# Top-2 answers added in the feature attention, switch answers in the scan's program; the scan's beginning spread over more engines

## The diff under test

The loading and adding of the answers leaves the two expert layers. A new class holds the answers; the next layer's program loads them behind its barrier and adds them. For the top-2 answers the sync engine's queue loads the first choice and ScalarE's the second, and VectorE does both additions: q = 0 to 2 each ahead of its statistics, q = 3 to 5 before the loop, q = 6 and 7 in the loop's rounds 1 and 2. For the switch answers VectorE adds q = 0 to 4 and GpSimd q = 5 to 7. In the scan's beginning the statistics now come in three parts (four tiles, four tiles, 24 tiles); the roots of the third part are a power of -0.5 on GpSimd; ScalarE loads its function tables ahead by a one-column activation, and takes Silu of the first convolution straight from the bank; the first step sizes are added and multiplied whole on VectorE instead of half there and half on GpSimd; second-batch work (`silu_xc(1)`, `project(1)`) and `keep_normed` 0 and 1 move into the loop; and TensorE gets four extra matmuls whose result nobody reads.

```diff
+class Answers:
+    def load(self, eng, k):
+        for q in range(B):
+            at = 1 + k * NT * P + q * S
+            eng.dma_start(self.rows[:, k, q * TPS:(q + 1) * TPS, :], self.y_rows[at:at + S, :].rearrange("(t p) d -> p t d", p=P)).then_inc(self.loaded[q], 16)
+
+    def add(self, chip, dve, chain, q):
+        dve.wait_ge(self.loaded[q], 16 * self.top)
+        for k in range(self.top):
+            for n in range(q * TPS, (q + 1) * TPS):
+                ins = dve.scalar_tensor_tensor(chip.x[:, n, :], self.rows[:, k, n, :], self.gates[:, k, n:n + 1], chip.x[:, n, :], ALU.mult, ALU.add)
+            chain.link(ins)
...
# block_experts and switch_blocks: the loads, ScalarE's scaling and VectorE's additions at the end are deleted
...
# feature_attention
             def _(sp):
+                answers.load(sp, 0)
                 experts.load(sp)
...
-                statistics(0)
...
-                for q in range(1, AHEAD):
+                for q in range(AHEAD):
+                    answers.add(chip, dve, c, q)
                     statistics(q)
+                for q in range(AHEAD, 6):
+                    answers.add(chip, dve, c, q)
...
                     if i < B:
                         shift(i)
+                    if i in (1, 2):
+                        answers.add(chip, dve, c, 5 + i)
...
             def _(act):
+                answers.load(act, 1)
...
# selective_scan, GpSimd
+                def add_answers(q):
+                    pool.wait_ge(answers.loaded[q], 16)
+                    chip.apart(pool)
+                    for n in range(q * TPS, (q + 1) * TPS):
+                        ins = pool.tensor_scalar(answers.rows[:, 0, n, :], answers.rows[:, 0, n, :], answers.gates[:, 0, n:n + 1], chip.zeros[:, 0:1], ALU.mult, ALU.add)
+                    c.link(ins)
+                    pool.tensor_tensor(tiles(q), tiles(q), answers.rows[:, 0, q * TPS:(q + 1) * TPS, :], ALU.add).then_inc(added, 1)
...
+                for q in POOL_ADDS:
+                    add_answers(q)
+                late_scales()
                 split_left(0)
                 split_last(0)
-                add_step(0, slice(1, CH))
-                weigh_step(0, slice(1, CH))
...
# selective_scan, ScalarE
-                deviations(0, FIRST, 0)
+                turn_to(ACT.Sqrt)
+                deviations(0)
                 rows_of(0)
                 act.wait_ge(zeroed, 1)
                 affine(0)
-                deviations(FIRST, NT, 1)
+                deviations(1)
                 rows_of(1)
-                for j in range(CH):
-                    take_conv(0, j)
-                silu_xc(0)
+                turn_to(ACT.Silu)
+                conv_to_silu(0)
                 affine(1)
+                turn_to(ACT.Exp)
                 take_bc(0)
+                act.wait_ge(cleared, 1)
+                split_first(0)
                 for j in range(CH):
                     take_dt(0, j)
                 exp_dt(0)
                 log_dt(0)
-                act.wait_ge(cleared, 1)
-                split_first(0)
                 split_mid(0)
-                for j in range(CH):
-                    take_conv(1, j)
-                silu_xc(1)
-                split_done(0)
+                turn_to(ACT.Exp)
                 act.wait_ge(held.a_ready, 2)
                 for m in range(NA):
                     decay(m)
-                keep_normed(0)
-                keep_normed(1)
+                split_done(0)
+                for j in range(CH):
+                    take_conv(1, j)
+                decay(NA)
+                take_c(0)
+                silu_xc(1)
                 for m in range(M):
                     q, n = divmod(m, N)
-                    decay(m + NA)
-                    if m in pool_no:
+                    if m:
+                        decay(m + NA)
+                    if m in pool_no and m:
                         take_c(m)
+                    if m in (9, 14):
+                        keep_normed((9, 14).index(m))
...
# selective_scan, VectorE
+                for k in range(len(PARTS)):
+                    statistics(k)
+                    gains(k)
                 dve.wait_ge(log_ready, 1)
-                dve.tensor_tensor(dt[0][:, 0, :], dt[0][:, 0, :], work[:, 0, :], ALU.add).then_inc(dt0_ready, 1)
+                dve.tensor_tensor(dt[0][:], dt[0][:], work[:], ALU.add).then_inc(dt_ready, 1)
...
-                dve.tensor_tensor(du[0][:, 0, :], dt[0][:, 0, :], xc[0][:, 0, :], ALU.mult).then_inc(du0_ready, 1)
+                dve.tensor_tensor(du[0][:], dt[0][:], xc[0][:], ALU.mult).then_inc(du_ready, 1)
...
# selective_scan, TensorE
+                keep_running(3)
                 turn(0)
...
                 turn(1)
+                keep_running(1)
                 project(0)
...
-                project(1)
-                for job in (("conv", 1, 0), ("conv", 1, 1)):
-                    bk.wait_read(pe, job, 0)
                 spread(0)
                 for m in range(M):
                     q, n = divmod(m, N)
                     spread(m + 1)
+                    if m == 0:
+                        project(1)
+                        for job in (("conv", 1, 0), ("conv", 1, 1)):
+                            bk.wait_read(pe, job, 0)
```

More of the change, by code:

```diff
@@ L604, in route @@
     picks = [chip.sb(ctx, f"{L}_pick{k}", [P, NT, E8]) for k in range(top or 0)]
-    pick_gates = chip.sb(ctx, f"{L}_pick_gates", [P, top, NT]) if top else None
+    if top and pick_gates is None:
+        pick_gates = chip.sb(ctx, f"{L}_pick_gates", [P, top, NT])
     if capacity:
@@ L729, in route, with __init__ @@
     return (gates, picks, pick_gates) if top else gates
+class Answers:
+    def __init__(self, chip, ctx, name, top, slots, rows=None):
+        self.top, self.y_rows = top, chip.nc.dram_tensor(f"{name}_y_rows", (slots, D), F32, kind="Internal").ap()
+        self.rows = chip.sb(ctx, f"{name}_answers", [P, top, NT, D]) if rows is None else rows
+        self.gates = chip.sb(ctx, f"{name}_answer_gates", [P, top, NT])
+        self.loaded = [chip.nc.alloc_semaphore(name=f"{name}_answers_loaded{q}") for q in range(B)]
+    def load(self, eng, k):
[8 more added lines that the diff above has]
+            chain.link(ins)
 GB = 2 * P
@@ L892, in _ @@
                     sp.wait_ge(sent[u], len(range(u, NB, NY)) * (16 * Q))
[L893 to L897, removed]
             @block.gpsimd
@@ L937, in _ @@
                         ins.then_inc(g_ready, 1)
[L938 to L944, removed]
             @block.vector
@@ L975, in _ @@
                 take_answer(NB - 1)
[L976 to L987, removed]
             @block.tensor
@@ L1030, in _, with top2_glu_experts @@
                 answer(NB - 1)
-def top2_glu_experts(chip, w):
+def top2_glu_experts(chip, w, answers):
     L = "l0f"
@@ L1036, in top2_glu_experts @@
         xn_rows = chip.nc.dram_tensor(f"{L}_xn_rows", (1 + NT * P, D), F32, kind="Internal").ap()
-        y_rows = chip.nc.dram_tensor(f"{L}_y_rows", (1 + 2 * NT * P + blocks_of(2, GB) * GB, D), F32, kind="Internal").ap()
         with ExitStack() as first:
             normalise_and_route(chip, first, L, w["router_w"], turned_out=False, rows_out=xn_rows)
-        _, picks, pick_gates = route(chip, ctx, L, E8, None, top=2)
+        picks = route(chip, ctx, L, E8, None, top=2, pick_gates=answers.gates)[1]
         expert, source, target = place(chip, ctx, L, 2, picks, GB)
-        block_experts(chip, L, 2, xn_rows, y_rows, expert, source, target, pick_gates, w["in"], w["out"], ACT.Gelu_apprx_tanh, True)
+        block_experts(chip, L, 2, xn_rows, answers.y_rows, expert, source, target, w["in"], w["out"], ACT.Gelu_apprx_tanh, True)
 class SwitchWeights:
@@ L1086, in _ @@
                     sp.wait_ge(sent[u], len(range(u, NB, NY)) * 16)
-                for i in range(B):
-                    at = 1 + i * S
-                    sp.dma_start(answers[:, i * TPS:(i + 1) * TPS, :], y_rows[at:at + S, :].rearrange("(t p) d -> p t d", p=P)).then_inc(answered[i], 16)
             @block.gpsimd
@@ L1173, in _ @@
                 take_answer(NB - 1)
[L1174 to L1178, removed]
             @block.tensor
@@ L1213, in _, with switch_experts @@
                 answer(NB - 1)
-def switch_experts(chip, w, held):
+def switch_experts(chip, w, held, answers):
     L = "l1f"
@@ L2116, in prepare, with feature_attention @@
         pool.tensor_scalar(self.scaled_bias[:, 1:2], self.bk, float(DH1) ** -0.25, 0.0, ALU.mult, ALU.add).then_inc(self.prepared, 1)
-def feature_attention(chip, held, experts):
+def feature_attention(chip, held, experts, answers):
     nc = chip.nc
@@ L2584, in rates, with selective_scan @@
         act.mul(self.a_neg[:], self.a_neg[:], -1.0).then_inc(self.a_ready, 1)
-def selective_scan(chip, held):
+def selective_scan(chip, held, answers):
     nc = chip.nc
@@ L2592, in selective_scan @@
     NA, NB, ND, NH, NC = 2, 4, 3, 5, 3
-    FIRST = TPS
```

(67 more changed lines are left out.)

36 lines of the change are left out of this document (12 added, 24 removed).

## The program it belongs to

```python
# layer 2: top-2 experts
expert_gate, expert_index = jax.lax.top_k(probs, K)             # K = 2 of E = 8
out = jnp.sum(expert_gate.reshape(B, S, K, 1) * out, axis=2)    # gate times answer, two per token
# layer 3: feature attention, on _layernorm(x)
# layer 4: switch experts: one expert per token
y = jnp.einsum('te,eth->th', onehot, ye) * gate[:, None]
# layer 5: selective scan, which itself begins with a layer norm
mu = jnp.mean(x, axis=-1, keepdims=True)
var = jnp.mean(jnp.square(x - mu), axis=-1, keepdims=True)
xn = (x - mu) * lax.rsqrt(var + eps) * ln_w + ln_b
xc = _silu(causal_conv(x_in) + conv_b)
dt = jax.nn.softplus(dt_r @ W_dt + b_dt)
h = h * exp(dt * A) + dt * B_t * u_t ; y = sum_n h * C_t        # per token, 16 states
```

## The kernel as it stood

| what | time |
|---|---|
| median of 3 runs | 3122.59 us (3121.12 to 3124.43) |
| the profiled execution's own time | 3121.31 us |
| its span | 3119.5 us |
| top-2 layer: last scatter issued / answers' first load issued / last addition ends | 518.34 / 520.62 / 539.65 us |
| feature attention: first operation / first statistics of q = 0 done | 540.75 / 542.24 us |
| switch layer: last scatter issued / answers' first load issued / last addition ends | 862.73 / 865.05 / 876.78 us |
| scan: first operation / layer norm rows of q = 0 on ScalarE begin | 877.78 / 880.13 us |
| adding one answer to four tiles on VectorE | 1.14 us |
| statistics of four tiles on VectorE, with the aggregation | 1.3 us |
| scan instruction of 128x1024, x128 | 2279 ns each, 290.3 us busy, 8.7 us idle before |
| one table load on ScalarE | 1.28 us |
| one `tensor_scalar` x4 / one 128x512 `tensor_tensor` on GpSimd | 1.73 / 1.04 us |

### Profiler output for the unedited kernel

The page is one execution under the profiler, slowest core; times in us unless marked ns, Lnnn a source line. Parts: engine busy times, 40 slices in busy tenths (PEclk is TensorE's granted clock), DMA queues, the critical chain, the costliest instruction groups (busy, mean ns, idle before and its releaser), DMA issues. The chain is left out here.

```text
span 3119.5 us, 44372 instructions
## 1 busy us (share of the span) xinstructions
PE 2789.1 (89%) x14293; PEld 1745.6 (56%) x14320; DVE 1637.8 (53%) x4050; ACT 1511.3 (48%) x3080; POOL 1582.1 (51%) x1609
## 2 busy tenths in 40 slices
PE   6796996996759889767989999999999999999999
PEld 4565995875723333337974444444444444777776
DVE  4436445655359999974325555555555555211112
ACT  3431333323557777622325666666666664433333
POOL 0012774523739999943435555555555554699100
PEclk9898998987979999998989999999999999999999
DMA  5001666101122222233000000000000000000000
GB/s 174 0 26 65 204 207 174 45 9 35 49 69 75 81 75 76 78 113 125 23 12 1 1 0 0 0 0 0 0 0 0 0 0 9 20 8 8 14 7 28
DMA packets 90998, 141.34 MB, mean 45 GB/s; under 512 B 12315, under 2 KB 48038, under 8 KB 90838
## 3 DMA queue, kind: packets, MB, share of 16 engines
q1 hardware_dynamic: 80726, 118.93, 11.7%
q0 software_dynamic: 9728, 19.94, 2.5%
q10 hardware_dynamic: 384, 0.46, 0.1%
HBM read 122.71 MB, written 24.97 MB: 47 GB/s over the span
## 5 line engine op out<-in xcount | busy, mean ns | idle before, releaser
L1791 POOL TENSOR_TENSOR l3a_p<-l3a_p,l3a_rden 128x512 f32<-128x512 f32 x512 | 521.5, 1040 | 482.0 <-DVE l3a_rden L1827 479.2
L1817 DVE CUSTOM_DVE_ANT_0 l3a_p<-bank,relative_bias 128x512 f32<-128x512 f32 x512 | 333.4, 689 | 213.6 <-PE bank L1966 206.7
L1887 ACT ACTIVATE l3a_p<-l3a_p,l3a_low 128x512 f32<-128x512 f32 x512 | 365.4, 719 | 4.6 <-DVE l3a_low L1817 4.6
L1975 PEld LDWEIGHTS bank<-ident,l3a_p 128*128 128x128 f32 x2048 | 228.5, 141 | 162.5 <-issue 157.8
L2708 POOL TENSOR_TENSOR l2a_dBu<-l2a_du,l2a_bs 128x1024 f32<-128x1024 f32 x128 | 299.2, 2350 | 33.0 <-DVE l2a_h L2932 31.6
L1893 ACT COPY l3a_pT<-bank 128x512 f32<-128x512 f32 x256 | 150.2, 587 | 324.1 <-PE bank L1975 323.7
L2932 DVE TENSOR_TENSOR_SCAN l2a_h<-bank,l2a_dBu 128x1024 f32<-128x1024 f32 x128 | 290.3, 2279 | 8.7 <-ACT bank L2839 8.7
L1560 ACT ACTIVATE l3f_h<-bank,l3f_b 128x512 f32<-128x512 f32 x256 | 175.1, 687 | 244.8 <-PE bank L1668 241.4
L1966 PE MATMUL bank<-l3a_kT,l3a_qT 64*128 64x512 f32 x1024 | 291.2, 645 | 1.4 <-DVE l3a_low L1817 0.7
L1975 PE MATMUL bank<-ident,l3a_p 128*128 128x128 f32 x2048 | 273.6, 277 | 0.6 <-ACT l3a_pT L1893 0.5
L1677 PEld LDWEIGHTS bank<-l3f_w,l3f_h 128*128 128x128 f32 x2048 | 237.7, 192 | 27.2 <-issue 27.2
(11 more groups left out here) (516 smaller groups left out, 4883.2 us busy)
## 6 DMA issues: line engine op xcount, KB each, us to landing
l2a_bs<-l2a_b_rows SPq DMA_DIRECT2D x128, 256.0 KB, 3.0
l0fe_wi<-in_L_ffn_in_dram SPq DMA_DIRECT2D x40, 516.0 KB
l0fe_wo<-in_L_ffn_out_dram SPq DMA_DIRECT2D x40, 320.0 KB, 3.4
by_place<-by_distance SPq DMA_DIRECT2D x16, 512.0 KB, 15.2
relative_bias<-by_place SPq DMA_DIRECT2D x16, 448.0 KB, 11.3
l0fe_answers<-l0f_y_rows SPq DMA_DIRECT2D x16, 256.0 KB, 5.2
l3f_w<-in_L_ffn_W_dram SPq DMA_DIRECT2D x16, 256.0 KB, 3.0
switch_out<-in_L_ffn_out_dram SPq DMA_DIRECT2D x1, 2560.0 KB, 14.0
```

The costliest lines, as they stand in the source:

```text
L1791: ins = pool.tensor_tensor(a, a, rden[:, t, h:h + 1].to_broadcast([P, S]), ALU.mult)
L1817: bk.drain(dve.tensor_tensor_reduce(p[u % 2][h][:, t, :], ps(job)[:], bias[:, u % HP * 2 + h, b0:b0 + S], 1.0, 3.0e38, ALU.add, ALU.min, l ...
L1887: ins = act.activation(a, a, ACT.Exp, bias=low[h][:, t:t + 1], scale=-1.0, accum_out=den[:, t, h:h + 1])
L1975: ins = pe.transpose(ps(job)[:, t * P:(t + 1) * P], p[u % 2][h][:, t, kt * P:(kt + 1) * P], chip.ident[:])
```

## Timing with the edit

The edit hardly moved the run time (+0.43%).

The changed kernel takes 3137.49 us (median of 15 runs, 3126.27 to 3143.61); the kernel before, timed beside it, 3121.81 us (15 runs, 3118.26 to 3134.65). The ratio is 1.0043 with a 95% interval of 1.003 to 1.0057, so the change made the kernel about 13 us slower by the ratio (the medians lie 15.7 us apart). Single executions of the changed kernel spread over 17 us; the profiled one took 3143.22 us and stands at the upper end, so that the two traces are 21.9 us apart, more than the medians.

A forecast was written before the change was run, and what follows sets the result against it. It took each layer's own chain to bound the time, with VectorE nearly always busy behind the scan's fourth recurrence. Feature attention 6 us and scan 12 us: 3122.6 - 6 - 12 = 3104.6; forecast 3104.5 us, between 3097 and 3112.

The forecast's parts named there:

- The barrier need only wait for the scatters, so the feature attention begins near 521.6 us.: Between top-2 layer and feature attention: the barrier waits only for the scatters; attention begins near 521.6 us instead of 540.75.
- the two seams' expected gain: Top-2 layer to feature attention: net 6 us; switch layer to scan: 12 us at the fourth recurrence.
- Its first answers land about 4 us behind the load: Feature attention's beginning: answers land near 525.3 us; VectorE then adds and takes statistics without a pause to about 543.8.
- VectorE, not TensorE, starts the first reduction.: Feature attention: TensorE's first features there by 541.5 us; first reduction near 544 instead of 554.6, 10.6 us earlier.
- give back 2 x 2.3 us: Feature attention's rounds 1 and 2: additions ahead of work for which VectorE had no idle time cost 2 x 2.3 us.
- The scan's first recurrence 16 us earlier than before (at 901 us): Scan's beginning: layer begins 11.7 us earlier; first recurrence near 901 us instead of 917.3, 16 us earlier.
- ScalarE pays 4 us between the third and the fourth recurrence.: Scan: Silu of q = 1, projection wait and two table loads before the fourth `decay`; fourth recurrence 12 us earlier.
- Behind it VectorE is nearly always busy, so this carries to the end.: Scan behind the fourth recurrence: VectorE nearly always busy, so the 12 us gained there carries to the kernel's end.
- The strongest way to the slower side: Additions delay every attention round; ScalarE limits the scan's first 16 steps: about 25 us back, near 3130 us; slower 0.02.

## Looking back

### Why the prediction was wrong

The forecast was 3104.5 us, 18 us faster; the kernel became about 13 us slower. The main cause is that the additions of the top-2 answers moved onto the chain of the feature attention, in which TensorE's next matmuls wait for VectorE, and where each costs more than it did. The half with the top-2 answers in the feature attention, run alone, took 3140.15 us beside 3124.59 us of before (ratio 1.0056); the scan's half alone took 3124.73 us (ratio 0.9992). In the traces the stretch from the attention's first operation to VectorE's row reduction in its eighth round is 34.8 us longer (15.5 + 19.3), against 14.8 us gained by the earlier beginning. The profiled execution took 3143.22 us, more than the median, and a part of its loss goes with TensorE's lower clock: with the additions in the same place, but unread matmuls in TensorE's idle time and a higher mean clock, an execution took 107.6 us instead of 119.1 us from the first to the eighth round. How much of these 11.5 us the additions bring about is not shown.

Point by point:

- **"The barrier need only wait for the scatters, so the feature attention begins near 521.6 us."** Missed. It began at 527.39 us, 7.6 us behind the last scatter's issue instead of 3.3 us. GpSimd's queue drains its indirect DMAs before the barrier, for 8.38 us here and 7.80 us in the switch layer. Before, the additions covered that; of the two seams' expected gain 4.4 and 5.2 us went there, some 9.5 us together. The drain was in the trace of before as well, 8.38 and 7.80 us long.
- **"Its first answers land about 4 us behind the load", and VectorE adds and takes statistics without a pause, ready for the first reduction at 543.8 us.** Mis-sized: the first addition began 5.1 us behind the layer's first operation, and the 24 additions of the fourth to sixth batch element took 8.40 us instead of 6.9 us. Together VectorE was ready 25.1 us after the beginning, where 22.2 us had been counted.
- **"VectorE, not TensorE, starts the first reduction."** Missed. TensorE's matmul for the first batch element's values stood 6.93 us idle behind the output bias, 0.29 us of VectorE work that the program has after six batch elements of additions, and the first reduction began 29.3 us after the beginning, not 22.4 us; the last 3.94 us of that VectorE waited for TensorE. That VectorE's additions set the time was right; that the engine behind them waited with its work undone was overlooked. With all eight batch elements added ahead of the loop, putting the bias first took 4.0 us off the stretch from the first addition to the first reduction (24.7 us instead of 28.7 us). What it gives in the kernel's time was not isolated: that run also had later loads, and came out even (ratio 1.0022, as against 1.0018 with only the additions ahead of the loop).
- **The additions of the last two batch elements in rounds 1 and 2 of the loop "give back 2 x 2.3 us".** The mechanism was right and the size three times too small: 14.4 us in the traces. With these additions moved ahead of the loop, those rounds fell from 21.7 and 21.9 us to 14.4 and 14.8 us. The additions themselves took 4.80 and 4.72 us there instead of 2.31 us, with single ones at 1206 ns instead of 340 ns while GpSimd worked. And TensorE, idle 2.46 and 3.98 us while it waited for them, ran at a mean granted clock of 0.77 to 0.84 of 2.4 GHz from 600 to 620 us; in an execution with unread matmuls in TensorE's idle time and a mean clock of 0.89 to 1.00 in these rounds, the same additions cost at most 7.8 us. In the runs, moving them ahead of the loop won back 5 to 8 us.
- **The rounds behind them.** Not foreseen. In the profiled execution three later rounds took 16.4 us, where at the high level they take 14.8 us; before had one such round. This also happens with no addition in the loop, and in the trace of the run with the scan's half alone, whose feature attention is unchanged, three rounds took 16.4 us. Unread matmuls on TensorE ahead of the loop and in rounds 1 and 2 did not stop it (3139.24 us). Of the 19.3 us it is 2 x 1.6 = 3 us, and it belongs at least in part to the spread between executions.
- **The scan's first recurrence 16 us earlier than before (at 901 us), of which 11.7 us for the layer's beginning.** Missed. From the first operation to the first recurrence the changed kernel took 1.9 us more, where 4.6 us less had been forecast. The spreading of the scan's head puts GpSimd's power of 24 columns, twice 4.17 us, ahead of GpSimd's splits and, by VectorE's order, ahead of the step sizes: the logarithm was there at 922.0 us, the step sizes were added at 926.4 us. The prediction has no term for it, though a 4-column power was in the trace of before, at 1.05 us. A smaller part is the first projection, 20.5 us behind the layer's first operation where 19.4 us had been counted. Both are read from the trace; no run isolates them.
- **ScalarE pays 4 us between the third and the fourth recurrence.** Held, a little more: the stretch from the first to the fourth grew by 5.7 us, with VectorE waiting 6.72 us.
- **"Behind it VectorE is nearly always busy, so this carries to the end."** Held, to 1.2 us. For the scan's half the four stretches (-6.5, +1.9, +5.7 and +1.2 us) came to about 2 us more in the trace, and to no difference in the runs, where 12 us less had been forecast.

The strongest way to the slower side that the prediction named had two parts. Additions that delay the attention's rounds came about, in two rounds; ScalarE as the scan's limit did not, as the stretch behind the fourth recurrence grew by 1.2 us only. The slower side had been given 2 chances in 100.

### What to carry to other kernels

Work that follows a layer is worth moving across its barrier only if something else there isn't waited for: look for what the barrier will wait for once the work is gone, the queue's drain on every engine included. Price moved work at its new place, beside the work that the other engines have there (VectorE's additions beside GpSimd took up to 1206 ns instead of 340 ns), and follow what stands behind it in that engine's program: here a 0.3 us operation that frees a bank stood behind 20 us of additions. And a power on GpSimd costs more with more columns: about 1.05 us for 4, 4.17 us for 24.

### What the runs showed of the hardware

- The drain at the end of GpSimd's program with the scatters is listed at 8.38 us (top-2 layer) and 7.80 us (switch layer), equal in both kernels, and ends 6.6 and 7.6 us behind the start of the last scatter's issue. In the top-2 layer of the changed kernel the sync engine's queue, which waited for the scatters to land, went on at 522.0 us, 4.4 us before the drain's end.
- The power (ALU.pow) on GpSimd took 1.03 to 1.05 us on 128x4 (1.26 us once, beside VectorE's additions) and 4.17 us on 128x24.
- A VectorE addition of 128x128 with two operands in on-chip memory took 342 to 351 ns in the kernel before, and 336 to 1206 ns, with a median of 344 ns, in the changed kernel, where GpSimd worked beside some of them.
- TensorE's granted clock differs in the same rounds between two executions of the same feature attention: the kernel before has one round of 16.4 us, the run with the scan's half alone three. In three cases it stood low right behind an idle time of 2.3 to 4.0 us in the loop (in the changed kernel's round 1 the sixteen matmuls behind it took 3.31 us, where the kernel before has 1.99 us); the kernel before has a mean of 0.83 from 630 to 640 us with the engine busy throughout. What decides it stays open.
